# Two-layer graph attention, 4096 nodes: adjacency cast to bf16 by DMAs, both branches read by ScalarE

**Trace summary.** One profiled execution on the slowest core, in us unless ns is written; L12 is line 12 of the kernel. 1 busy time (PEld: TensorE's weight loads), 2 busy tenths in 40 slices (PEclk: granted clock), 3 DMA queues, 4 the chain that ended last, 5 costly groups with the idle time before them and its releaser, 6 DMA issues. The chain is left out here.

```text
span 2457.6 us, 58353 instructions
## 1 busy us (share of the span) xinstructions
PE 2393.1 (97%) x23701; PEld 1646.8 (67%) x23701; DVE 1666.0 (68%) x4738; ACT 1489.3 (61%) x2392; POOL 242.5 (10%) x305
## 2 busy tenths in 40 slices
PE   6898999999999999999999989999999999999999
PEld 3544999999999999999744445555544444444444
DVE  6678999999999999999965233333433344444553
ACT  3368888888888888877533344443444444444552
POOL 0000000000000000000000011111111211232331
PEclk9999999999999999999999999999999999999999
DMA  8876384848484848453164165555666677889996
GB/s 224 188 227 160 110 197 136 197 135 200 136 196 135 199 135 198 134 130 113 33 145 95 56 142 137 137 146 139 160 153 160 169 180 186 191 202 217 230 236 139
DMA packets 749230, 393.46 MB, mean 160 GB/s; under 512 B 479384, under 2 KB 707488, under 8 KB 746912
## 3 DMA queue, kind: packets, MB, share of 16 engines
q1 hardware_dynamic: 744720, 381.33, 62.8%
q10 hardware_dynamic: 4240, 8.39, 1.1%
HBM read 182.46 MB, written 91.29 MB: 111 GB/s over the span
## 5 line engine op out<-in xcount | busy, mean ns | idle before, releaser
L1058 PE MATMUL bank<-xs,mask 128*128 128x129 f16 x16384 | 969.2, 220 | 21.4 <-DVE mask L1167 18.6
L1058 PEld LDWEIGHTS bank<-xs,mask 128*128 128x128 bf16 x16384 | 950.4, 97 | 40.5 <-DVE mask L1167 32.9
L1096 ACT ACTIVATE sign<-f2b,f 128x512 bf16<-128x512 f32 x1024 | 670.8, 714 | 152.9 <-DVE mask L1167 148.5
L1670 PE MATMUL bank<-v,pT 128*128 128x512 f16 x3072 | 688.4, 379 | 0.3 <-DMA pT<-third_row 0.3
L1167 DVE TENSOR_SCALAR mask<-sign,qm 128x512 bf16<-128x512 bf16 x2048 | 601.4, 349 | 11.1 <-PE bank L1058 0.7
L1670 PEld LDWEIGHTS bank<-v,pT 128*128 128x128 f16 x3072 | 300.2, 98 | 332.8 <-DMA pT<-third_row 0.8
L1643 PE MATMUL bank<-hT 128*128 128x512 f16 (+3 forms) x1728 | 365.4, 361 | 2.3 <-PEq L1267 2.3
L1705 ACT ACTIVATE e_row<-bank 128x512 f32<-128x512 f32 (+2 forms) x136 | 76.1, 559 | 463.0 <-DVE cmax L1773 462.9
L1157 DVE TENSOR_TENSOR sign<-sign,aT 128x1024 bf16<-128x1024 bf16 x512 | 351.1, 686 | 6.2 <-ACT sign L1096 6.2
L1773 DVE CUSTOM_DVE_ANT_0 pr<-bank,neg 128x512 f32<-128x512 f32 (+3 forms) x144 | 93.0, 646 | 374.6 <-PE bank L1643 374.2
L1643 PEld LDWEIGHTS bank<-hT 128*128 128x128 f16 x1728 | 165.7, 98 | 180.4 <-issue 2.8
(11 more groups left out here) (165 smaller groups left out, 1522.5 us busy)
## 6 DMA issues: line engine op xcount, KB each, us to landing
stage<-in_adj_dram SPq DMA_DIRECT2D x128, 512.0 KB, 4.9
adj_scratch<-row_bf SPq DMA_DIRECT2D x128, 256.0 KB, 2.9
neg<-adj_scratch SPq DMA_DIRECT2D x256, 128.0 KB, 2.6
e_scratch<-e_col SPq DMA_DIRECT2D x112, 256.0 KB, 2.4
pr<-e_scratch SPq DMA_DIRECT2D x15, 1024.0 KB, 5.7
y_scratch<-x_in SPq DMA_DIRECT2D x32, 256.0 KB, 4.4
f2b<-f_scratch SPq DMA_DIRECT2D x32, 256.0 KB, 4.3
y<-y_scratch SPq DMA_DIRECT2D x8, 1024.0 KB, 5.8
```

What stands on the lines that cost most here:

```text
L1058: op = nc.tensor.matmul(slot(h % 2, i), mask[:, t4, br, it * P:(it + 1) * P], xs[:, h, bass.ds(q * 4 + t4, 1), br, pt, 0:XW].rearrange("p ...
L1096: last = nc.scalar.activation(sign[:, q % 2 * 2 + u, j, :], f2b[:, h % 2, :], ACT.Sign, bias=k.f12[:, h, bass.ds(q * 4 + 2 * u + j, 1)])
L1670: last = nc.tensor.matmul(bank[6 + t % 2][:], pT[:, g // 2, a, g % 2 * 4 + j, :], v[:, b, g * 4 + j, :], start=(g == 0 and j == 0 and a == b),
```

**Timings so far.**

- three runs: 2460.13, 2462.37 and 2463.53 us; median 2462.37
- the profiled execution: 2459.44 us
- its span, first to last instruction: 2457.6 us, granted clock 0.993
- `front`: 0 to about 224 us
- matmuls of `attend0` (L1058): 226.8 to 1213.8 us
- `project1` and `attend1`: 1214 to 2457.6 us
- PE, DVE, ACT, POOL busy: 97, 68, 61 and 10% of the span
- adj loads by SP: 128 of 512 KB, 4.9 us each to landing

**Task.**

```python
support = (inputs @ weight).reshape(N, H, D).transpose(1, 0, 2)
f1 = jnp.einsum('hnd,hdo->hn', support, weight_u)[:, None, :]
f2 = jnp.einsum('hnd,hdo->hn', support, weight_v)[:, :, None]
logits = f1 + f2
w = jnp.where(logits >= 0, logits, SLOPE * logits)
masked = w * adjacency[None]
mask = masked != 0
z = jnp.where(mask, masked, NEG)
attn = jax.nn.softmax(z, axis=-1) * mask
out = jnp.einsum('hij,hjd->hid', attn, support)
...
out = out + bias
out = out + inputs @ proj_w + proj_b
```

**Modification.** Three things.

The adjacency. `stage`, `row_bf`, `load_pair`, `to_bf` and `store_pair` go, on SP and on ACT, in `front` and in `attend0`. In their place POOL issues DMAs from the fp32 adj in DRAM straight to `bf_dram`, which cast on the way: a chunk's 512 rows in `NK` = 4 DMAs of 512 x 1024. In `front` the first one waits until the first 26 tiles of y are stored, and the others for `mm` to reach 32 + 3, 6 and 9. In `attend0` number n of 28 waits until PE has ended head n - 2 (two may be issued at the start), so each is issued about two heads before SP's transposes need it. `turn_quad` waits for `k.cast`.

The reading of a head. ACT reads both branches (`read_out`, eight operations on PSUM) into one tile `part` [P, 2, IT, XW]. DVE adds the branches in one operation of 516 columns, makes the reciprocal in two operations rather than three, then ACT multiplies the four blocks by it (`scale_part`, four operations of 128 columns in SBUF), and DVE adds the head to `y` in one operation of 512 columns. Places move: `READ_AT[3]` from 3 to 4, and the additions from quad 5 to 6 of head 0, from quad 0 to 1 and from quad 5 to 7 of head 3. PE's wait for free banks is on `part_done` instead of `sum_done`.

The layout. XP is 132, so slices of `xs` lie 264 bytes apart. `y`, `w0T`, `den16` and the masks are placed elsewhere in SBUF.

```diff
-XP = DH + 2
+XP = DH + 4
...
+            pool.wait_ge(y_stored[0], (NT - LATE) * 16)
+            for i in range(NK):
+                if i:
+                    pool.wait_ge(mm, NT + CAST_STEP * i)
+                nc.gpsimd.dma_start(bf_dram[0:IC, i * N // NK:(i + 1) * N // NK],
+                                    adj[0:IC, i * N // NK:(i + 1) * N // NK]).then_inc(k.cast[0][i], 16)
             pool.wait_ge(l1_local, 2)
...
-    READ_AT = (3, 3, 6, 3)
-
-    ADD_AT = {(0, 5): H - 1, (2, 4): 0, (3, 0): 1, (3, 5): 2}
+    READ_AT = (3, 3, 6, 4)
+
+    SCALE_AT = {(0, 6): H - 1, (1, 6): 0, (3, 1): 1, (3, 7): 2}
+    ADD_AT = {(0, 6): H - 1, (2, 4): 0, (3, 1): 1, (3, 7): 2}
...
+        for br in range(2):
+            for i in range(IT):
+                last = nc.scalar.activation(part[:, br, i, :], slot(h % 2, br * IT + i), ACT.Copy,
+                                            scale=k.expo[:, 2 + br, h, bass.ds(c * IT + i, 1)])
+        last.then_inc(s["part_done"], 1)
+
+    def scale_part(act, c, h):
+
+        act.wait_ge(s["den_done"], (c * H + h) * 2 + 2)
         for i in range(IT):
-            last = nc.scalar.activation(part[i], slot(h % 2, i), ACT.Copy,
-                                        scale=k.expo[:, 2, h, bass.ds(c * IT + i, 1)])
-        last.then_inc(s["part_done"], 1)
+            last = nc.scalar.activation(part[:, 0, i, 0:DH], part[:, 0, i, 0:DH], ACT.Copy, scale=dinv[:, i:i + 1])
+        last.then_inc(s["part_scaled"], 1)
...
         dve.wait_ge(s["part_done"], c * H + h + 1)
-        for i in range(IT):
-            last = nc.vector.scalar_tensor_tensor(
-                out=part[i], in0=slot(h % 2, IT + i),
-                scalar=k.expo[:, 3, h, bass.ds(c * IT + i, 1)], in1=part[i],
-                op0=ALU.mult, op1=ALU.add)
-        last.then_inc(s["sum_done"], 1)
+        nc.vector.tensor_tensor(out=part[:, 0], in0=part[:, 0], in1=part[:, 1], op=ALU.add
+                                ).then_inc(s["sum_done"], 1)
...
-        dve.wait_ge(s["den_done"], hh * 2 + 2)
+        dve.wait_ge(s["part_scaled"], hh + 1)
...
-        for i in range(IT):
-            ys = y[:, i, h * DH:(h + 1) * DH]
-            last = nc.vector.scalar_tensor_tensor(out=ys, in0=part[i][:, 0:DH], scalar=dinv[:, i:i + 1],
-                                                  in1=ys, op0=ALU.mult, op1=ALU.add)
-        last.then_inc(s["y_added"], 1)
+        ys = y[:, :, h * DH:(h + 1) * DH]
+        nc.vector.tensor_tensor(out=ys, in0=part[:, 0, :, 0:DH], in1=ys, op=ALU.add).then_inc(s["y_added"], 1)
...
+        @block.gpsimd
+        def _(pool):
+            for c in range(1, NIC):
+                for i in range(NK):
+                    n = (c - 1) * NK + i
+                    if n >= 2:
+
+                        pool.wait_ge(s["mask_free"], (n - 1) * NT * H // NK + FREE0)
+                    nc.gpsimd.dma_start(bf_dram[c * IC:(c + 1) * IC, i * N // NK:(i + 1) * N // NK],
+                                        adj[c * IC:(c + 1) * IC, i * N // NK:(i + 1) * N // NK]
+                                        ).then_inc(k.cast[c % 2][i], 16)
```

More of the change, by code:

```diff
@@ L206, in front @@
     y_stored = [sem(f"p0_y_stored{i}") for i in range(2)]
-    bf_stored = [sem(f"p0_bf_stored{i}") for i in range(2)]
-    stage_in = [sem(f"p0_stage_in{i}") for i in range(2)]
+    k.cast = [[sem(f"cast{u}_{i}") for i in range(NK)] for u in range(2)]
     aT_in = sem("p0_aT_in")
-    scaled, x_high, x_low, mm, y_done, s_hi, s_lo, f_ps, f_done, bf_done = (sem("p0_" + n) for n in (
-        "scaled", "x_high", "x_low", "mm", "y_done", "s_hi", "s_lo", "f_ps", "f_done", "bf_done"))
+    scaled, x_high, x_low, mm, y_done, s_hi, s_lo, f_ps, f_done = (sem("p0_" + n) for n in (
+        "scaled", "x_high", "x_low", "mm", "y_done", "s_hi", "s_lo", "f_ps", "f_done"))
     steps, local_done, g_out, arg_done, e_done, fac_done, f2_ps, f2_sb, f2_out, l1_local, l1_out = (
@@ L340, in _ @@
                     "i p -> (i p)").partition_broadcast(P)).then_inc(k.f2_in[h], 16)
-            for i in range(len(PAIR2)):
-                store_pair(6 + i)
-                if i == 3:
+            for q in range(NQ):
+                if q == NQ // 2:
                     sp.wait_ge(l1_local, 2)
-                if i >= 3:
-                    turn_quad(i - 3)
-            for q in range(len(PAIR2) - 3, NT // 4):
                 turn_quad(q)
@@ L802, in attend0 @@
     m = Map(nc, k.attend_at)
-    stage, row_bf, aT = k.stage, k.row_bf, k.aT
+    aT = k.aT
     f2b = k.f2b
     m.at += 2 * IC * 4
+    part = m("part", [P, 2, IT, XW], FP32, 4)
     sign = m("sign", [P, 4, 2, IC], BF16, 2)
     mask = m("mask", [P, 4, 2, IC], BF16, 2)
-    k.y_at = m.at
+    assert m.at <= k.attend_at + 25 * 1024, m.at
+    k.y_at = m.at = (nc.sbuf_usable_end - IT * D * 4) // 32 * 32
     y = m("y", [P, IT, D], FP32, 4)
-    part_b = m("part_b", [P, 2, XW], FP32, 4)
     assert m.at <= nc.sbuf_usable_end, m.at
     m = Map(nc, k.spent_at)
-    part_a = m("part_a", [P, 2, XW], FP32, 4)
     den = m("den", [P, IT], FP32, 4)
@@ L839, in attend0 @@
     passed = [sem(f"a0_passed{i}") for i in range(3)]
-    stage_in = [sem(f"a0_stage_in{i}") for i in range(2)]
-    bf_stored = [sem(f"a0_bf_stored{i}") for i in range(2)]
     aT_in = [sem(f"a0_aT_in{i}") for i in range(NQ)]
-    bf_r = bf_dram.rearrange("(c i p) n -> p c i n", i=IT, p=P)
     f2_in = k.f2_in
@@ L852, in attend0 @@
     ROW_LOW_AT = {(3, 1): 0, (3, 2): 1, (3, 3): 2, (3, 5): 3}
-    SIGN0, EDGE0, MASK0, FREE0, SUM0, Y0 = 17, 2, 7, 4, 2, 1
-    PAIR_AT = ((1, 2, 4, 5, 7), (1, 3), (1, 2, 4, 5, 7), (0, 2, 4, 6))
-    PAIRS = [(h, q) for h in range(H) for q in PAIR_AT[h]]
-    assert len(PAIRS) == NP
-    adj_r = adj.rearrange("(c i p) n -> p c i n", i=IT, p=P)
+    SIGN0, EDGE0, MASK0, FREE0, Y0 = 17, 2, 7, 4, 1
     y0_r = y0_dram.rearrange("(c i p) d -> p c i d", i=IT, p=P)
@@ L899, in combine @@
         dve.wait_ge(s["part_done"], c * H + h + 1)
[L900 to L905 removed]
+        nc.vector.tensor_tensor(out=part[:, 0], in0=part[:, 0], in1=part[:, 1], op=ALU.add
+                                ).then_inc(s["sum_done"], 1)
     def denominator(dve, c, h):
         hh = c * H + h
[L910 to L914 removed]
+        dve.wait_ge(s["sum_done"], hh + 1)
+        nc.vector.tensor_scalar(dinv[:], part[:, 0, :, DH], 1e-30, ratio, ALU.max, ALU.mult
+                                ).then_inc(s["den_done"], 1)
     def inverse(dve, c, h):
@@ L964, in attend0 @@
     tail = k.tail = Kept()
+    tail.scale_part = scale_part
     tail.store_y, tail.read_out, tail.deviation, tail.normalize = store_y, read_out, deviation, normalize
@@ L968, in attend0 @@
     tail.inverse_deviation, tail.shift_of = inverse_deviation, shift_of
[L969 removed]
+    tail.part_done, tail.all_parts = s["part_done"], NIC * H
     with nc.Block() as block:
@@ L1127, in chunk @@
                             read_out(act, pc, ph)
+                        if (h, q) in SCALE_AT and (h or pc is not None):
+                            scale_part(act, c if h else pc, SCALE_AT[h, q])
                         if h == 1 and prev is not None:
@@ L1318, in product @@
                 elif n == NB - 3:
-                    pe.wait_ge(tail.sum_done, tail.all_sums)
+                    pe.wait_ge(tail.part_done, tail.all_parts)
                 if n == KT:
@@ L1359, in _ @@
                     row_high(c + 1)
+                if c == 0:
+                    tail.scale_part(act, LAST, H - 1)
                 for j in range(NJ):
```

99 lines of the change are left out of this document (12 added, 87 removed).

**Predicted.** PE, busy 97% of the span, was taken to bound the kernel, through pauses behind DVE's masks and slow matmul steps. Pauses 17 + slices 26 - tail 0.8 = 42 us less, so 2420 us, range 2406 to 2450.

**Effect.** Run time went down by 0.96%.

The changed kernel takes 2438.52 us, the median of four runs (2435.75 to 2439.24), against 2461.41 for the kernel before, four runs beside it: ratio 0.9904, 95% interval 0.9887 to 0.9921. That is 23 us less, where the forecast had 42.

What follows compares the result with a forecast made beforehand.

Steps and rivals of the forecast that it cites:

- likeliest case: Whole kernel: the forecast of 2420 us, own range 2410 to 2430, chance 0.53.
- first rival: Attention's matmuls stay at 57.8 ns because the longer step belongs to new weights, not the slice: 2441 us, chance 0.20.
- The slices of `xs`: Attention's 129-column matmuls: aligned slices save 1.6 ns each, 26 us in all, bounds 0 and 67 us.
- its sign of being wrong: In attention, a clean head staying at 29.6 us (28.8 forecast) would show the forecast wrong.
- What bounds: PE is busy 97% of the span; its attention pauses, 3.35 us a chunk, end on DVE's masks; ACT has room.
- DVE's operations: Per attention head: new addition, reciprocals and addition to `y` take 1.0 us less; largest piece between masks 1.65 to 0.97.
- The pauses: In attention, heads 3 and 0 lose their pauses, head 1 keeps 1.2 us a chunk: 17 us, ends 8 and 27.
- ACT, SP and POOL in the front: ACT's changed work, SP's stores and POOL's first casts give nothing; all eight `aT` transposes in by about 200 us.
- The casts: In attention, each cast takes between 2 and 20 us, two heads lie between issue and need: hidden.
- third rival: In attention, POOL's descriptors hold DVE up; 8% more DVE time makes 2493 us, chance 0.12.
- the fourth: In attention, casts come late through the lock on POOL's side; at 35 us a cast 2590 us, chance 0.04.
- Behind attention: After the last head, the addition to `y` waits for ACT's scaling: 0.8 us slower, ends 0 and 2.

Runs made afterwards that it cites:

- e1: The changed kernel with XP = 130 again in place of 132, nothing else different: 2437.88 us, ratio 0.9902 to the kernel before; attention 966.8 us against 964.0.
- e7: The changed kernel with masks of row blocks 0 and 2 used for 1 and 3 too, so weights change every 4 matmuls: 2442.51 us, one run.
- e5: The changed kernel with a tile's 16 matmuls reordered: per branch, four row blocks with the first fp16 part, then four with the second: 2428.51 us, ratio 0.9869.
- e2: The changed kernel with a head read by the old operations at the old quads, keeping casts, front and XP = 132: 2460.23 us, ratio 0.9997 to before.
- e3: The changed kernel with its new operations, but readings, scalings and additions to y at the old quads: 2444.16 us, ratio 0.9934 to before, attention 971.0.
- e9: e5 with head 1's reading two quads later, its scaling in head 2, and the reciprocal ahead of the weights' low halves behind attention: 2424.3 us, ratio 0.9857.
- e10: e9 with head 0's reading at quad 2 instead of 3, its scaling and addition to y at quad 5 instead of 6: 2422.08 us, ratio 0.9842.

**Why the prediction was right or wrong.**

The sign and the stated range held; the size did not: 23 us where 42 were forecast, and 2438.5 lies outside the likeliest case's own 2410 to 2430. The range held because it was drawn to take in the first rival. The failed step is the term "The slices of `xs`": 26 us forecast, 2.8 measured by e1. It laid the whole excess over the 512-column row on the slices' places, though the alternation of short and long steps was seen; XP = 132 could take away only the one exception in sixteen. A clean head of 29.52 us is nearly the 29.6 that the prediction had named as its sign of being wrong.

The rival with unchanged matmuls has 2441 us, close to what was measured, and its sum (17 + 5 - 1 = 21) is the span's 20.7. Its reason, new weights, is refuted by e7 and more strongly by e5, where each matmul has new weights and the step is shorter; nor did DVE hide nearly all of head 1, which kept 0.95 us. That the sum came out so near is partly luck: 19.9 of pauses, 3.1 of PE's step, and 2.3 lost ahead of attention and behind it. By the Trainium skill ("TensorE: Matmul & The Clock Gate", section "Wait — 56ns, not 53.3ns?") an estimate for a step of 129 columns is 56.3 ns; the lowest of a whole head here is 56.66, with one slice, and 57.66 with the slices as they are, so for this stage the trace does not agree.

The other steps, in their order:

- *What bounds.* That PE's pauses stem from DVE's clusters, and that ACT has room, is shown by e2 (nothing gained from 117 us of copies taken off ACT) and e3 (15.8 us from DVE's operations).
- *DVE's operations.* Forecast 1.0 us a head, measured 1.0 (0.57 and 0.45). The forecast's own terms, 0.55, 0.13 and 0.44, add up to 1.1; the new addition stepped at 0.71 in place of 0.61, since the next operation needs its result, and that took the 0.1 back. The largest piece between two masks became 1.08 us, not 0.97. A saving of 1.0 us in each of four heads is 4 a chunk, against pauses of 3.35, and still heads 3 and 0 need the new places for their last 0.2 and 0.3 us (e3).
- *The pauses.* Forecast 17 us (15 and 2), measured 19.9 (17.0 and 2.9). Heads 3 and 0 came out clean as forecast, and head 1 kept 0.95 where 1.2 had been left. In e5, where PE is 0.4 us a head quicker, head 1's pause is 1.28: the link that the forecast made between PE's step and the pause is there.
- *ACT, SP and POOL in the front.* Nothing forecast. SP's eight transposes to `aT` were in by 202 us (forecast about 200). PE's second half of the front has its 83.04 us again; attention starts 0.6 us later, and its first half waits 7.6 us for x's transposes in place of 6.0. That is no cost of the change: in the other profiles with this same front attention starts anywhere from 224.3 to 228.0 us. Forecast was 226 to 227, measured 227.4.

```profile
146.72 55.18 SPq L282 DMA_TRANSPOSE aT<-adj_scratch x8
```

- *The casts.* Hidden, as forecast: 10.5 us within the bounds of 2 and 20. The third rival did not come: with twice the casts masks still take 347 ns in the mean. Nor did the fourth: two casts together land in 16.1 us. By the Trainium skill ("SBUF — State Buffer", section "Who interferes with whom") such masks and POOL's preparing of descriptors can block each other; the traces agree in kind, with 4 of 56 masks beside a cast at 426 to 428 ns in the changed kernel, and it is too little to show in the mean or in the time.
- *Behind attention.* Forecast 0.8 us more for ACT's scaling. The rows show what stood in the way:

```profile
1194.92 0.23 DVE L864 TENSOR_SCALAR dinv<-part,small 128x4 f32<-128x4 f32 x1
1195.06 2.73 DVE L908 SCALAR_TENSOR_TENSOR w_parts<-w_sb,small,w_parts 128x512 f16<-128x512 f32 x4
1197.71 0.17 DVE L869 RECIPROCAL dinv<-dinv 128x4 f32<-128x4 f32 x1
1197.92 1.28 ACT L839 ACTIVATE part<-part,dinv 128x128 f32<-128x128 f32 x4 [1.69 <-DVE dinv L869]
1199.23 0.69 DVE L878 TENSOR_TENSOR y<-part,y 128x512 f32<-128x512 f32 x1 [1.35 <-ACT part L839]
```

The reciprocal stands behind 2.73 us of the weights' low halves, and ACT's scaling behind the reciprocal. The addition to `y` comes 1199.23 - 1191.39 = 7.84 us after attention's last matmul starts, against 1219.84 - 1213.80 = 6.04 before. PE passes on only part of it: the second layer's first product starts 1361.11 - 1191.39 = 169.7 us after that matmul, where it was 169.2. The runs with the changed kernel's tail have 169.2 to 169.8, so the tail cost 0.5 us at most, and whether it cost anything these profiles do not tell. With the reciprocal first the addition comes at 6.50 and the product at 169.4 in e9, at 169.0 in e10. The other 1.2 us of the span lie behind, where the programs are the same and where the twelve profiles took anything from 1074.1 to 1078.7 us.

**What to carry to other kernels.**

Where one engine's clusters of small work use up a lead that it gains slowly, both fewer operations and places further apart give PE its time back, and they were worth 15.8 and 7.0 us here; work taken from an engine that itself waits was worth nothing. Before a longer step is put down to a layout, average the steps by place in the loop and look at which operand changes at the long ones: ordering a tile's matmuls so that the moving slice stays for four of them gave 0.4 us a clean head at no cost, four times what the aligned slices gave. Look at all instances of a piece before its time is taken from one: here one reading in 31 took 1.42 us and the others 1.08. An operation that needs the result of the one just ahead of it waits for that one's full recorded duration (the statistics behind the addition to `y` start 0.71 to 0.73 us after it), and only an independent one follows sooner (a mask behind the same addition, 0.60).
